# The attention stage of a macaron block: eight bodies written out, or a loop of hardware iterations

## The chip, the cores and the metric

The kernel runs on one core of a Trainium2 chip. TensorE (PE) multiplies, VectorE (DVE) and ScalarE (ACT) do elementwise work, GpSimd (POOL) does some masks, and SyncE (SP) issues the DMAs. Each engine has its own stream of instructions, and the engines wait for one another through semaphores. The time is device microseconds (us) of one execution, lower is better. The kernel before takes 1709.43 us, the median of 3 runs (1708.03 to 1710.48).

## The reference

The input is x of 2 x 2048 tokens by 256 features. Three layers follow one another, each added to x: half a feed-forward layer, causal attention with 16 heads of 16 features, and the same half feed-forward layer again. Each takes a layer norm of x as its input.

```python
x = x + 0.5 * ffn(layernorm(x), k0, k1, k2, s0, s1, s2)
x = x + attn(layernorm(x), w_q, w_k, w_v, w_o, b_o)
x = x + 0.5 * ffn(layernorm(x), k0, k1, k2, s0, s1, s2)
# attn: scores = q @ k.T / 4, keys after the query set to -1e9, softmax over the keys, @ v, @ w_o.T + b_o
# ffn:  h = relu(s0 * [x, -x] @ W0) * 2;  h = relu(s1 * h @ W1) * 2;  s2 * h @ W2, with W of +1 and -1
```

## The kernel before

The program has three stages. **Stage A** runs over eight chunks of 512 tokens: layer norm, the first feed-forward layer, and the projections q, k and v, which go to DRAM. **Stage C** runs over the same chunks: output projection and second feed-forward layer. In both stages the engines run chunks 1 to 6 or so in loops of the hardware (`pe.Fori(1, NCH - 1)` at lines 1015 and 1366 for TensorE, 868 for VectorE in stage A): one copy of the instructions, a counter in a register, and a branch back at the end. What a wait compares with is then worked out in a register.

**Stage B**, which the change is about, is attention. The 16 heads are taken in 8 pairs for each of the 2 batches. Two pairs make a *body* (`BODY_PAIRS = 2`), and there are 8 bodies (`BODIES`). Within a body the order is fixed by tables (`PV_POINTS`, `OWN_POINTS`, `AHEAD_POINTS`), the same in each body. A pair has 20 steps (`STEPS`), a step has four blocks of scores:

- TensorE computes a block of transposed scores into one of three PSUM banks (`scores`, line 1180), after ACT has emptied the bank (semaphore `exp_done`).
- ScalarE takes the exponential into `probs` (line 1141), after TensorE is done (`st_ready`) and the slot of `probs` is free (`pv_done`).
- GpSimd zeroes what lies above the diagonal (line 1096). TensorE multiplies the four blocks of a step with v three steps later (`products`, line 1199), 8 matmul records for 4 blocks, as the operands are 32 bit wide.
- Beside this, TensorE and VectorE work out the row maxima for later steps: `pe_item` (line 567, with a mask at 571) and a reduction by `dve_item` (line 586). A "turn" (lines 575 and 599) transposes finished maxima, and SyncE copies them as extra rows of q (line 605, semaphore `rows_in`).
- SyncE loads the next pair (17 DMAs, lines 302 to 304) and stores results (line 1050).

Before the change, stage B is a Python loop on every engine, so all eight bodies stand in the program one after the other with constants in their waits. Bodies 0 and 7 differ from the others a little (`first`, `last`), bodies 1 to 6 are alike. The program of the five engines is fetched from DRAM while it runs: the profile shows this as queues of kind "instruction".

Of the kernel before, what the change touches and what calls it, by code (L numbers as in the profile page):

```python
# [50 lines left out]
BODIES = BATCH * PAIRS // BODY_PAIRS  # L51
# [196 lines left out]
def build(nc, x, w_q, w_k, w_v, w_o, b_o, k0, k1, k2, s0, s1, s2, out):  # L248
# [8 lines left out]
    with ExitStack() as top:  # L257
# [780 lines left out]
        with ExitStack() as st:  # L1038
# [7 lines left out]
            @block.sync  # L1046
            def _(sp):
                def store(pair, n, i):
                    wait(sp, se.ctx_done, n + 1)
                    sp.dma_start(ctx_scr[bass.ds(pair, 1), :, i * CH:(i + 1) * CH].rearrange("o p n -> (o p) n"),  # L1050
                                 ctx_out[:, i % 2, :]).then_inc(ctx_st[i % 2], 16)

                def body(it, last):
                    for u in range(BODY_PAIRS):
                        pair = it * BODY_PAIRS + u
                        base = pair * S_USES + len(AHEAD)
                        turns = [(b, x[1], use) for step in schedule(u, last and u == 1) for b, x, use in step if x[0] == "turn"]
                        order = [turns[0], "load", 0, 1, turns[1]] + turns[2:3] + [2] + turns[3:4] + [3]
                        for x in order:
                            if x == "load":  # L1060
                                wait(sp, se.pv_done, pair * STEPS)
                                if last and u == 1:
                                    load_ctx(sp, 0, 0)
                                else:
                                    load_pair(sp, 1 - u, pair + 1)
                                continue
                            if last and u == 1 and x == QCH - 2:
                                wait(sp, sc.ctx_n, 1)
                                load_ctx(sp, 0, 1)
                            if isinstance(x, int):  # L1070
                                store(pair, pair * QCH + x, x)
                            else:
                                sp_rows(sp, x[0], x[1], base + x[2])

                sp_rows(sp, 0, 1, AHEAD.index(("turn", 1)))
                sp.wait_ge(sa.qk_st, NCH * 128)
                sp.wait_ge(sa.v_st, NCH * 64)
                for it in range(BODIES):
                    body(it, it == BODIES - 1)
                for sem in ctx_st:  # L1080
                    sp.wait_ge(sem, 8 * BATCH * PAIRS * QCH)

            @block.gpsimd
            def _(pool):
                def body(it):
                    for g, (u, s) in enumerate(body_steps):
                        if not diagonal(s):
                            continue
                        i = chunk_of[s]
                        for par in range(2):  # L1090
                            kb, _, c0 = step_slots(s)[2 * par]
                            w = (kb - TPC * i + 1) * P - c0
                            pool.wait_ge(se.exp_done, it * EXPS + 4 * g + 2 * par + 2)
                            pool.sem_inc(se.gate_pool, 1)
                            view = probs[:, g % P_SLOTS, 2 * par:2 * par + 2, c0:c0 + w]
                            nc.gpsimd.affine_select(out=view, in_=view, compare_op=ALU.is_ge, fill=0.0,  # L1096
                                                    base=c0 - (kb - TPC * i) * P, pattern=[[0, 2], [1, w]],
                                                    channel_multiplier=-1).then_inc(se.mask_done, 1)

                for it in range(BODIES):  # L1100
                    body(it)

            @block.vector
            def _(dve):
                for n in range(len(EARLY), len(AHEAD)):
                    dve_early(n)

                def body(it, last):
                    for u in range(BODY_PAIRS):
                        pair = it * BODY_PAIRS + u  # L1110
                        for step in schedule(u, last and u == 1):
                            for buf, x, use in step:
                                i = x[1] if x[0] == "turn" else x[1] // TPC
                                owner = pair if buf == u else pair + 1
                                dve_item(buf, x, pair * S_USES + len(AHEAD) + use, (len(AHEAD) + use) % 2, owner * QCH + i)

                for it in range(BODIES):
                    body(it, it == BODIES - 1)

            @block.scalar  # L1120
            def _(act):
# [29 lines left out]
                                evacuate(n)  # L1151

                body(0, first=True)
                for it in range(1, BODIES - 1):
                    body(it)
                body(BODIES - 1, last=True)

# [1 line left out]
            def _(pe):  # L1159
# [64 lines left out]
                            products(g)  # L1224

                body(0, first=True)
                for it in range(1, BODIES - 1):
                    body(it)
                body(BODIES - 1, last=True)

# [163 lines left out]
```

## Time and profile before

| what | before |
|---|---|
| time, median of 3 | 1709.43 us |
| the profiled execution, own time | 1709.43 us |
| its span in the profile | 1707.7 us |
| granted TensorE clock, mean | 0.993 |
| stage A, about | 0 to 475 us |
| stage B, about | 475 to 1324 us |
| stage C, about | 1324 to 1708 us |

The page of the profile gives, in its parts: the busy time of each engine; the span in 40 slices; the DMA queues; the chain of work that ended last; the costliest groups; and the DMA issues with their time to landing. The stretches (windows) give the same busy times for any part of the span. The timeline lists instructions in order of time. The profile models the end of a matmul, so two matmuls in a row may overlap in it by some 0.17 us. Register instructions and branches are not listed in these views.

### The profile page before, as it was taken

Reading aid. Unit: us, or ns where it says so; the run is one execution under the profiler, and the core shown is the slowest. Engines: PE = TensorE matmul, PEld = TensorE weight load, DVE = VectorE, ACT = ScalarE, POOL = GpSimd, SP = SyncE. Lnnn points to the kernel's source line nnn. Section 1 sums busy time; section 2 is a strip of 40 time slices with the busy share of each in tenths; the row PEclk is TensorE's granted clock in tenths of the full one; section 3 lists DMA queues with packets and bytes.
Section 4 is the critical chain, followed back from the end, with each engine's and each line's share of the span. In section 5 each row is a group of like instructions: output and inputs, shape, how many; then the busy total and the mean of one; then the engine's idle time right before and its main releaser. Section 6 shows DMA issues by size and latency. Waiting matters only on the chain.

```text
span 1707.7 us, 27320 instructions
## 1 busy us (share of the span) xinstructions
PE 1659.0 (97%) x9872; PEld 691.0 (40%) x9872; DVE 1161.7 (68%) x1746; ACT 957.3 (56%) x1703; POOL 158.9 (9%) x310
## 2 busy tenths in 40 slices
PE   6899999999999999999999999999999799999998
PEld 3455555555522222222222222222222355555554
DVE  6535553455578888888888888888886666666632
ACT  2223322232278888888888888888888222222221
POOL 4100000000011110111101111011111000000000
PEclk9999999999999999999999999999999899999999
DMA  5011013110132012220122201222113111113000
GB/s 169 0 50 50 3 46 86 49 49 0 50 100 53 30 50 63 57 63 24 46 63 57 62 30 41 63 57 63 37 38 120 56 50 50 49 49 108 14 11 15
DMA packets 115731, 88.50 MB, mean 52 GB/s; under 512 B 76081, under 2 KB 95153, under 8 KB 115633
## 3 DMA queue, kind: packets, MB, share of 16 engines
q1 hardware_dynamic: 115632, 87.20, 18.3%
q8 instruction: 61, 1.00, 0.2%
q14 instruction: 38, 0.30, 0.1%
HBM read 49.15 MB, written 37.75 MB: 51 GB/s over the span
## 4 chain that ended last, share of the span: by engine, by line
PE 94%; DVE 3%; DMA 1%; SPq 1%; ACT 0%; issue 0%; DVEq 0%
PE ffn_mm L399 25%; PE ffn_mm L1180 17%; PE ffn_mm L1199 16%; PE ffn_mm L387 7%; PE ffn_acc L415 7%; PE ffn_acc L567 5%; PE ffn_tr L567 5%; PE ffn_mm L664 3%; PE ffn_tr L571 2%; PE ffn_acc L676 2%; PE ffn_acc L487 1%; PE ffn_tr L374 1%; PE ffn_acc L571 1%; DVE qk L1259 1%; DMA qk<-ctx_scr 1%; DVE ln_xn L366 1%
## 5 line engine op out<-in xcount | busy, mean ns | idle before, releaser
L1141 ACT ACTIVATE probs<-ffn_mm,exp_scale 128x512 f32<-128x512 f32 (+3 forms) x1280 | 714.0, 637 | 113.1 <-PE ffn_mm L1180 105.4
L586 DVE TENSOR_REDUCE m_part<-ffn_acc 128x2 f32<-128x1024 f32 (+1 forms) x314 | 351.3, 1119 | 73.9 <-PE ffn_acc L567 38.3
L399 PE MATMUL ffn_mm<-ffn_h1h,w 128*128 128x512 f16 x1024 | 389.4, 380 | 7.4 <-DVE ffn_h2l L452 7.4
L1180 PE MATMUL ffn_mm<-qk 66*128 66x512 f16 (+7 forms) x1280 | 386.6, 356 | 4.9 <-ACT probs L1141 4.9
L399 PE MATMUL ffn_mm<-ffn_h1l,w 128*128 128x512 f16 x1024 | 389.4, 380 | 0.0
L586 DVE TENSOR_REDUCE m_part<-ffn_tr 128x2 f32<-128x1024 f32 (+3 forms) x326 | 328.2, 1007 | 43.5 <-PE ffn_tr L571 29.0
L1199 PE MATMUL ffn_mm<-probs,v 128*32 128x512 f32 (+3 forms) x2560 | 312.6, 545 | 0.3
L445 ACT ACTIVATE ffn_h2h<-ffn_mm 128x512 f16<-128x512 f32 x128 | 76.2, 598 | 309.2 <-PE ffn_mm L399 294.7
L1180 PEld LDWEIGHTS ffn_mm<-qk 66*128 66x128 f16 (+1 forms) x1280 | 103.6, 97 | 290.8 <-ACT probs L1141 234.3
L452 DVE SCALAR_TENSOR_TENSOR ffn_h2l<-ffn_mm,ffn_h2h 128x512 f16<-128x512 f32 x128 | 86.3, 688 | 191.3 <-ACT ffn_h2h L445 191.3
L1096 POOL TENSOR_SCALAR_AFFINE_SELECT probs<-probs 128x256 f32<-128x256 f32 (+1 forms) x256 | 109.2, 427 | 759.5 <-ACT probs L1141 759.4
L445 ACT ACTIVATE ffn_h1h<-ffn_mm 128x512 f16<-128x512 f32 x128 | 76.5, 598 | 139.1 <-PE ffn_mm L387 139.1
L399 PEld LDWEIGHTS ffn_mm<-ffn_h1h,w 128*128 128x128 f16 x1024 | 100.4, 98 | 125.3 <-DVE ffn_h2l L452 7.9
L399 PEld LDWEIGHTS ffn_mm<-ffn_h1l,w 128*128 128x128 f16 x1024 | 100.4, 98 | 118.1 <-issue 1.4
L567 PE MATMUL ffn_acc<-qk 64*128 64x512 f16 (+1 forms) x628 | 116.4, 367 | 3.6 <-DVE m_part L586 2.8
L415 PE MATMUL ffn_acc<-w,ffn_h2h 128*128 128x256 f16 x512 | 113.8, 273 | 0.3 <-DVE ffn_h2l L452 0.3
L415 PE MATMUL ffn_acc<-w,ffn_h2l 128*128 128x256 f16 x512 | 113.7, 273 | 0.0
L567 PE MATMUL ffn_tr<-qk 64*128 64x512 f16 (+3 forms) x652 | 113.2, 343 | 0.2 <-DVE m_part L586 0.2
L452 DVE SCALAR_TENSOR_TENSOR ffn_h1l<-ffn_mm,ffn_h1h 128x512 f16<-128x512 f32 x128 | 88.6, 692 | 34.9 <-ACT ffn_h1h L445 34.5
L387 PE MATMUL ffn_mm<-ffn_xh,w 128*128 128x512 f16 x256 | 99.0, 387 | 3.4 <-DVE ffn_xl L431 2.4
L387 PE MATMUL ffn_mm<-ffn_xl,w 128*128 128x512 f16 x256 | 98.8, 386 | 0.0
L1199 PEld LDWEIGHTS ffn_mm<-probs,v 128*32 128x32 f32 x2560 | 50.7, 108 | 78.8 <-issue 56.1
(95 smaller groups left out, 1080.0 us busy)
## 6 DMA issues: line engine op xcount, KB each, us to landing
qk<-qk_scr SPq DMA_DIRECT2D x256, 64.0 KB, 2.9
ctx_scr<-ctx_out SPq DMA_DIRECT2D x64, 256.0 KB, 2.4
qk<-ctx_scr SPq DMA_DIRECT2D x64, 256.0 KB
v_scr<-v_pad SPq DMA_DIRECT2D x32, 256.0 KB, 2.9
v<-v_scr SPq DMA_DIRECT2D x16, 512.0 KB, 4.9
x_res<-L_attn_x SPq DMA_DIRECT2D x8, 512.0 KB, 3.9
qk_scr<-qk_hi SPq DMA_DIRECT2D x32, 128.0 KB, 1.8
qk_scr<-qk_lo SPq DMA_DIRECT2D x32, 128.0 KB, 1.8
```

The costliest lines, as they stand in the source:

```text
L387: ins = nc.tensor.matmul(f.mm[:, m % 4, :], w0[:, kt, m * P:(m + 1) * P], part[:, kt, :], start=(kt == 0 and part is f.xh), stop=(kt == DT ...
L399: ins = nc.tensor.matmul(f.mm[:, m % 4, :], w1[:, kt, m * P:(m + 1) * P], part[:, kt, :], start=(kt == 0 and part is f.h1h), stop=(kt == H ...
L415: ins = nc.tensor.matmul(f.acc[:, t // 2, t % 2 * D:(t % 2 + 1) * D], part[:, kt, t * P:(t + 1) * P], w2[:, kt, :], start=(kt == 0 and par ...
L445: nc.scalar.activation(dst[:, m, :], f.mm[:, m % 4, :], ACT.Relu).then_inc(hi, 1)
L452: nc.vector.scalar_tensor_tensor(out=dst[:, m, :], in0=f.mm[:, m % 4, :], scalar=0.0, in1=src[:, m, :], op0=ALU.max, op1=ALU.subtract).the ...
L567: ins = nc.tensor.matmul(s_ps[slot][:, h, 0:w], q_part(u, h, HEAD_ROWS[h], slice(t * P, (t + 1) * P)), k_part(u, h, HEAD_ROWS[h], slice(r ...
L571: ins = nc.tensor.matmul(s_ps[slot][:, h, w - P:w], ident_mask[:, :], mask[:, :], start=False, stop=True)
L586: nc.vector.tensor_reduce(m_part[u][:, t, :, r], s_ps[slot][:, :, 0:w], AX.X, ALU.max).then_inc(sb.s_done, 1)
L1096: nc.gpsimd.affine_select(out=view, in_=view, compare_op=ALU.is_ge, fill=0.0, base=c0 - (kb - TPC * i) * P, pattern=[[0, 2], [1, w]], chan ...
L1141: nc.scalar.activation(probs[:, g % P_SLOTS, j, c0:CH], st_ps[bank(k)][:, c0:CH], ACT.Exp, scale=exp_scale[:, 0:1]).then_inc(se.exp_done, 1)
L1180: nc.tensor.matmul(st_ps[bank(k)][:, c0:CH], k_part(u, h, rows, slice(kb * P, (kb + 1) * P)), q_part(u, h, rows, slice(i * CH + c0, (i + 1 ...
L1199: ins = nc.tensor.matmul(ctx_ps[row:row + 32, c0:CH], v_buf[u][:, kb, h * 32:(h + 1) * 32], probs[:, g % P_SLOTS, j, c0:CH], start=start, ...
```

## The change

Stage B of each engine becomes a hardware loop. The instructions of a body stand once and are run again with another counter.

- TensorE, ScalarE and SyncE keep bodies 0 and 7 as they are and run bodies 1 to 6 in a loop: six iterations, so five branches back.
- VectorE and GpSimd run bodies 0 to 6 in a loop: seven iterations, six branches back.

```diff
@@ block.sync @@
-                for it in range(BODIES):
-                    body(it, it == BODIES - 1)
+                body(0, False)
+                with sp.Fori(1, BODIES - 1) as it:
+                    body(it, False)
+                body(BODIES - 1, True)
@@ block.gpsimd @@
-                for it in range(BODIES):
+                with pool.Fori(0, BODIES - 1) as it:
                     body(it)
+                body(BODIES - 1)
@@ block.vector @@
-                for it in range(BODIES):
-                    body(it, it == BODIES - 1)
+                with dve.Fori(0, BODIES - 1) as it:
+                    body(it, False)
+                body(BODIES - 1, True)
@@ block.scalar @@
                 body(0, first=True)
-                for it in range(1, BODIES - 1):
+                with act.Fori(1, BODIES - 1) as it:
                     body(it)
                 body(BODIES - 1, last=True)
@@ block.tensor @@
                 body(0, first=True)
-                for it in range(1, BODIES - 1):
+                with pe.Fori(1, BODIES - 1) as it:
                     body(it)
                 body(BODIES - 1, last=True)
```

In the built program the following stands in one body of the loop, before and after. A register instruction works out the value of a wait; a waiting instruction of its own (an "event semaphore") is needed where one instruction would have to wait for two semaphores. TensorE's matmuls with their weight loads are 1424 instructions of a body in both.

| engine | instructions of a body before | in the loop after | of these, on registers |
|---|---|---|---|
| TensorE | 1424 + 122 waiting = 1546 | 1817 | 288, and the branch |
| ScalarE | 216 | 377 | 204, and the branch |
| VectorE | 120 | 218 | 105, and the branch |
| GpSimd | 64 | 98 | 33, and the branch |
| SyncE | 58 | 104 | 45, and the branch |

TensorE at the end of body 1 and the start of body 2, before. `ffn_mm<-qk` is a block of scores, `ffn_acc<-qk` and `ffn_tr<-qk` are items for the row maxima, `ffn_mm<-probs,v` are products:

```order
L567 MATMUL ffn_acc<-qk 128x512 [waits b_s_done]
L567 MATMUL ffn_acc<-qk 128x512
L567 MATMUL ffn_tr<-qk 128x384 [waits b_s_done]
L567 MATMUL ffn_tr<-qk 128x384
L571 MATMUL ffn_tr<-mask,ident_mask 128x128 x2
L1180 MATMUL ffn_mm<-qk 128x128 [waits b_exp_done]
L1199 MATMUL ffn_mm<-probs,v 32x512 [waits b_exp_done]
L1199 MATMUL ffn_mm<-probs,v 32x512 x3
L1180 MATMUL ffn_mm<-qk 128x128 [waits b_exp_done]
L1180 MATMUL ffn_mm<-qk 128x512 [waits b_exp_done,b_rows_in]
L1180 MATMUL ffn_mm<-qk 128x512 [waits b_exp_done]
```

The end of the loop of TensorE after the change, at the same place (lines are numbered 4 higher there):

```order
L567 MATMUL ffn_acc<-qk 128x512
L245 REGISTER_ALU
L567 MATMUL ffn_tr<-qk 128x384 [waits b_s_done]
L567 MATMUL ffn_tr<-qk 128x384
L571 MATMUL ffn_tr<-mask,ident_mask 128x128 x2
L245 REGISTER_ALU
L1184 MATMUL ffn_mm<-qk 128x128 [waits b_exp_done]
L1203 MATMUL ffn_mm<-probs,v 32x512 [waits b_exp_done]
L1203 MATMUL ffn_mm<-probs,v 32x512 x3
L245 REGISTER_ALU
L1184 MATMUL ffn_mm<-qk 128x128 [waits b_exp_done]
L1231 REGISTER_ALU
L1231 COMPARE_AND_BRANCH
```

The matmuls and their order are the same. Between them stand register instructions, and behind the last score stands the branch back to the start of the loop.

ScalarE at the end of body 1 and the start of body 2, before (`probs<-ffn_mm` is an exponential):

```order
L1141 ACTIVATE probs<-ffn_mm,exp_scale 128x256 [waits b_st_ready,b_pv_done]
L1141 ACTIVATE probs<-ffn_mm,exp_scale 128x256 [waits b_st_ready]
L1141 ACTIVATE probs<-ffn_mm,exp_scale 128x128 [waits b_st_ready] x2
L1141 ACTIVATE probs<-ffn_mm,exp_scale 128x512 [waits b_st_ready,b_pv_done]
L1141 ACTIVATE probs<-ffn_mm,exp_scale 128x512 [waits b_st_ready] x3
```

ScalarE at the start of the loop after the change:

```order
L1158 ISA
L245 ISA [waits b_pv_done]
L1145 ACTIVATE probs<-ffn_mm,exp_scale 128x512 [waits b_st_ready]
L245 REGISTER_ALU
L1145 ACTIVATE probs<-ffn_mm,exp_scale 128x512 [waits b_st_ready]
L245 REGISTER_ALU
L1145 ACTIVATE probs<-ffn_mm,exp_scale 128x512 [waits b_st_ready]
```

`ISA` is several register operations in one instruction. Before, the first exponential of a step was preceded by an instruction that waits for `st_ready`, and itself waited for `pv_done`; now a register instruction waits for `pv_done`, and the exponential itself waits for `st_ready`.

## Rows read from the trace of the kernel before

**Rows 1.** Page, part 1: busy us (share) xinstructions.

```profile
PE 1659.0 (97%) x9872; PEld 691.0 (40%) x9872; DVE 1161.7 (68%) x1746; ACT 957.3 (56%) x1703; POOL 158.9 (9%) x310
```

**Rows 2.** Page, part 4: the chain that ended last, by engine.

```profile
PE 94%; DVE 3%; DMA 1%; SPq 1%; ACT 0%; issue 0%; DVEq 0%
```

**Rows 3.** Stretches: an iteration of stage A, bodies 1, 2 and 7, others.

```profile
core 0: us, PE busy (x) PEld busy (x) DVE busy (x) ACT busy (x) POOL busy (x), PEclk, DMA share, GB/s
188.82:242.47 53.65, 53.65 (x274) 29.72 (x272) 26.32 (x61) 15.98 (x26) 2.83 (x4) 1.00 0.14 39
583.60:689.40 105.80, 105.52 (x713) 30.26 (x714) 87.93 (x113) 92.17 (x168) 13.49 (x32) 1.00 0.20 51
689.40:795.30 105.90, 105.62 (x717) 30.35 (x714) 88.03 (x113) 92.17 (x168) 13.49 (x32) 1.00 0.21 51
400.00:475.60 75.60, 70.71 (x353) 35.66 (x352) 44.10 (x88) 19.31 (x30) 5.55 (x8) 1.00 0.15 43
```

**Rows 4.** Timeline of TensorE, 686 to 692 us: start, us, what.

```profile
687.59 0.39 PE L567 MATMUL ffn_acc<-qk 64*128 64x512 f16 x2
687.82 0.33 PE L567 MATMUL ffn_tr<-qk 64*128 64x384 f16 x2
688.08 0.28 PE L571 MATMUL ffn_tr<-mask,ident_mask 128*128 128x128 f16 x2
688.20 0.22 PE L1180 MATMUL ffn_mm<-qk 66*128 66x128 f16 x1
688.35 1.06 PE L1199 MATMUL ffn_mm<-probs,v 128*32 128x512 f32 x8
689.35 0.45 PE L1180 MATMUL ffn_mm<-qk 128*128 128x128 f16 x2
690.04 0.39 PE L1180 MATMUL ffn_mm<-qk 128*128 128x512 f16 x1 [0.24 <-ACT probs L1141]
```

**Rows 5.** Timeline of ScalarE, 685.5 to 692 us.

```profile
687.22 1.61 ACT L1141 ACTIVATE probs<-ffn_mm,exp_scale 128x384 f32<-128x384 f32 x4 [0.28 <-PE ffn_mm L1180]
689.62 2.83 ACT L1141 ACTIVATE probs<-ffn_mm,exp_scale 128x128 f32<-128x128 f32 x5 [0.79 <-PE ffn_mm L1180]
```

**Rows 6.** DMA queues, bodies 1 to 6 (583.6 to 1218.6 us).

```profile
q8 instruction: 36, 0.59, 0.4%
q14 instruction: 20, 0.16, 0.1%
```

**Rows 7.** DMA queues, 188.82 to 242.47 us (stage A): all queues.

```profile
DMA packets 5312, 2.10 MB, mean 39 GB/s; under 512 B 4288, under 2 KB 5312, under 8 KB 5312
q1 hardware_dynamic: 5312, 2.10, 14.2%
```

**Rows 8.** Chain of work, whole span: start, us, what.

```profile
181.92 6.91 PE ffn_mm L387 x32
188.82 10.36 PE ffn_mm L399 x48
1668.73 27.63 PE ffn_mm L399 x128
```

**Rows 9.** DMA issues: KB each, us to landing.

```profile
qk<-qk_scr SPq DMA_DIRECT2D x256, 64.0 KB, 2.9
qk_scr<-qk_hi SPq DMA_DIRECT2D x32, 128.0 KB, 1.8
s_in<-L_ffn_s SPq DMA_DIRECT2D x3, 0.5 KB, 5.0
```

**Rows 10.** Waits, bodies 1 to 6: us, times, longest.

```profile
ACT probs L1141 <- PE ffn_mm L1180: 76.3, 156, 1.0
POOL probs L1096 <- ACT probs L1141: 554.1, 192, 17.6
SPq L605 <- DVE m_row L599: 233.2, 36, 11.2
```

**Rows 11.** Timeline of VectorE in stage A around its branch back.

```profile
252.41 2.16 DVE L366 TENSOR_SCALAR ln_xn<-x_res,ln_mv,ln_rstd 128x256 f32 x4
254.50 1.87 DVE L452 SCALAR_TENSOR_TENSOR ffn_h2l<-ffn_mm,ffn_h2h 128x512 f16<-128x512 f32 x3
```

**Rows 12.** Timeline of TensorE at the start of stage C.

```profile
1334.54 1.97 PE L374 MATMUL ffn_tr<-ident,ln_xn 128*128 128x128 f32 x8 [8.35 <-DVE ln_xn L366]
1338.95 0.61 PE L387 MATMUL ffn_mm<-ffn_xh,w 128*128 128x512 f16 x1 [2.44 <-DVE ffn_xl L431]
1341.82 0.38 PE L387 MATMUL ffn_mm<-ffn_xl,w 128*128 128x512 f16 x1
1342.04 0.38 PE L387 MATMUL ffn_mm<-ffn_xh,w 128*128 128x512 f16 x1
```

## The prediction

> **What bounds the kernel now.** I read the page first: TensorE is busy 97% of the span [rows 1] and makes 94% of the chain that ended last [rows 2]. The change touches stage B alone, so I read that stage by stretches. A body takes 105.8 us, with 105.52 us of TensorE busy, 92.17 of ScalarE and 87.93 of VectorE, all at granted clock 1.00; the next body repeats this within 0.1 us [rows 3]. TensorE's ends are modelled, so 105.52 is not the array at its peak, but it leaves only 0.28 us a body in which an idle gap is seen. ScalarE has 13.6 us free a body, VectorE 17.9. Time that TensorE loses at any point is therefore lost to the kernel, and time that another engine loses counts only where TensorE has run out of work that it may do.
>
> **The sum against which I work.** The profiled execution took 1709.43 us, 1.7 us more than its span, and is the median of the runs too. Bodies 1 to 6, six times 105.8 us, are 635 us of it. Bodies 0 and 7 and stages A and C keep their instructions on TensorE.
>
> **Part 1: register instructions.** TensorE gets 276 single register instructions a body (and 12 fused ones) and loses 18 waiting ones. Do they delay the array? No row shows a dense mix of them in stage B, so I take bounds. The nearest row is stage A, where TensorE already runs a loop with its waits in registers: 48 matmuls of L399 take 10.36 us there, 0.216 us each, and 128 of them in the last chunk, with constants and no loop, take 27.63 us, again 0.216 [rows 8]. A difference of zero is the lower end. For the upper end I count what the array does while a register instruction is handled: TensorE issues a pair of instructions in 0.06 us at its fastest here (L571 at 688.08, its second matmul and L1180 within 0.12 us [rows 4]), so an instruction costs at most 0.03 us of issue, and 1817 of them make 55 us of a body of 105.8. Before, 1546 made 46. There is cover twice over on average. If one in ten of the 276 stood where the array is empty, that would be 28 x 0.03 = 0.8 us a body, 5 us in six. I take zero, by the nearest row, and keep 5.
>
> ScalarE gets 201 single ones. An exponential takes 0.57 us of its engine at full load (from 687.22 on, four smaller ones in 1.61 us [rows 5]), and the register instruction for the next wait can be handled meanwhile. If all 168 activations of a body lost 0.03 us, that is 5 us against 13.6 us free, covered. VectorE's reductions take over 1 us each and it has 17.9 us free. GpSimd waits 554.1 us of the six bodies for ScalarE, and SyncE 233.2 us for VectorE [rows 10]: both have room. SyncE's loads now have their addresses in registers, 17 DMAs behind which a turn's rows (L605) queue; with an average of 233.2 / 36 = 6.5 us that SyncE waits ahead of such rows, 17 x 0.1 us fit in. Nothing for these, by their free time.
>
> **Part 2: the branch back, when the target is at hand.** In stage A, L387 ends the iteration and L399 begins the next. L387 starts at 181.92, lasts 6.91, and L399 goes on at 188.82 [rows 8]: no gap at all, and TensorE is busy 53.65 of the 53.65 us of an iteration [rows 3]. VectorE's branch lies between L366 (252.41, 2.16 us) and L452 at 254.50 [rows 11]: no gap either. The sequencer is ahead of the engine there, which is the cover. In stage B the same cover is smaller. The last instruction on which TensorE must be held up is the item whose matmuls start at 687.82. Behind it come 28 instructions up to the branch, at most 28 x 0.03 = 0.84 us, so the branch is reached by 688.66, while the array has work until the first score of the next body: the second of the two that start at 689.35 [rows 4], at 689.42. That leaves at least 0.76 us of cover. So with the target at hand a branch costs nothing, and part 2 is zero.
>
> **Part 3: the branch back, when the target is gone.** This is the term that decides. The program comes in packets over its own queues. In the six bodies, queue 8 moved 36 packets, 0.59 MB [rows 6]: 16 KB each. Six bodies of 1546 TensorE instructions are 9276, and 9276 / 36 = 258 for a packet, so queue 8 is TensorE's, a packet holds 256 instructions of 64 bytes, and six come in each body. Queue 14 moved 20 of 8 KB [rows 6], 128 instructions, for the others: (216 + 120 + 64 + 58) x 6 / 128 = 21. Each packet is fetched once, in order, ahead of use. In stage A, an iteration of TensorE (274 matmuls and 272 loads, with waits about 570 instructions, 2.2 packets [rows 3]) runs without one packet of queue 8 or 14 [rows 7]. So a loop that spans 3 packets stays in the engine's memory, even though it was followed by more.
>
> After the change, TensorE's loop is 1817 instructions: 7.1 packets, so it touches 8 or 9, three times as many as any loop shown here. If the memory keeps fewer than these plus the one fetched ahead, the start of the loop is gone when the branch is taken, and TensorE must wait for a fetch from DRAM. I can bound such a fetch only from the other DMAs. The fastest lands in 1.8 us (128 KB, a store), the loads of q and k in 2.9 us, and the slowest small one in 5.0 us [rows 9]. I take 2.9, as it is a load of the same order of size in the same stage. With the 0.76 us of cover, a branch loses 2.9 - 0.8 = 2.1 us of TensorE (1.0 with 1.8; 4.2 with 5.0). There are five: 10.5 us (5 to 21). It isn't made up later, since 0.28 us a body is all the room there is.
>
> ScalarE's loop is 377 instructions, 2.9 packets of 8 KB, so it touches 3 or 4; its branch can miss too. Its last four exponentials of the body are handed out early: by 687.7 it can be at the branch, the second of the four from 687.22 on. A fetch of 2.9 us ends at 690.6, and TensorE's first score of the next body comes at 689.42 + 2.1 = 691.5. So it lies behind TensorE's. The same goes for VectorE, 1.7 packets, GpSimd and SyncE, under one: they are no longer than what stage A keeps. Price zero, unless TensorE does not miss (below).
>
> The page "Runtime: NRT & Kernel Launch" of the Trainium skill, section "Instruction fetch mechanics", says that prefetch is purely sequential, and that a taken branch whose target is not in the current window of two pages forces a fetch before execution goes on. Taken literally, stage A's TensorE loop, which spans three packets, would fetch in every iteration, and the trace shows none there [rows 7]: the trace disagrees on the two pages. The same section gives TensorE a memory of 2048 instructions and the others 512; by it the loops of 1817 and 377 would fit as such, and the result would be that of rival B.
>
> **The sum.** 1709.4 + 0 (registers) + 0 (branches as such) + 10.5 (five fetches) = 1719.9 us, slower by 0.6%. I say 1719.5, leaning a little to the lower ends. Own range of this case: 1714 to 1730.
>
> **Rivals.** About 3.4 us (0.2%) is what a measurement of this kernel can tell from no change.
>
> A is the forecast above, chance 0.64.
>
> B: all loops stay at hand. For it speaks that no loop here has ever fetched again; against it that TensorE's would have to keep 8 or 9 packets where only 3 are shown. It costs nothing: 1709.4 us, 1708.5 to 1711. Queue 8 would show some 25 packets fewer. Chance 0.20.
>
> C: TensorE's loop stays, ScalarE's doesn't. ScalarE would be back at 690.6 where the first exponential of the next body is due at about 689.9 (one of 0.38 us before it, from 689.62 [rows 5]); 0.7 us late five times is 3.5: 1713 us. Chance 0.05.
>
> D, the other side, faster: ScalarE's first exponential of each step had an extra waiting instruction for `st_ready` ahead of it, which is gone. ScalarE waited for a score 156 times in six bodies, 76.3 us [rows 10]. If each wait ended 0.05 us sooner, 7.8 us would come back, at most, 1701.6 us; it decides only if TensorE is really held up by ScalarE although it shows 0.28 us idle a body, and it must give over 0.6 us a body to be seen, and B must hold as well. About half of it, 1705.5. Chance 0.05.
>
> E: more than one fetch per branch in series, or the clock. After 8.35 us without work and 2.44 more, TensorE's matmuls started 2.87 / 7 = 0.41 us apart between 1338.95 and 1341.82, and 0.22 after that [rows 12]: the level of 1.2 GHz, about 1.4 us lost. In the stretch of 400 to 475.6 us, with 4.9 us idle in all, the clock held at 1.00 [rows 3]. A stall of 2 us should leave it alone; if not, five times 3.5 is 17.5: 1727 us, and with two fetches in series 1734. Chance 0.06.
>
> **How the numbers follow.** Slower by over 0.2%: A, E, and half of C, 0.72. Same: B and half of C, 0.22. Faster: D and a little of B, 0.06. The predicted time is A's, 1719.5. The range takes in most of B's upper half down to 1709 and A up to 1728: low 1709, high 1728.
>
> **What would show it.** Right, step by step: TensorE's queue of instructions has about as many packets in bodies 1 to 6 as before or more (36 before); in five places some 105 us apart the timeline of TensorE shows a gap of 1 to 4 us between the last score of a body and the first of the next, put down to issue and not to another engine; within a body the period is 105.8 us as before. Wrong: a body that is longer all along (then part 1 has the wrong price), no gap and few packets (B), a gap that starts with ScalarE (C), or a body under 105.2 us (D).

## The result: 24.8 us slower, outside the range

The changed kernel took 1733.57 us (median of 4 runs, 1733.23 to 1737.15) where the kernel before took 1708.73 (1707.39 to 1710.48) beside it: ratio 1.0153, interval 1.0137 to 1.0169. The forecast was 1719.5, range 1709 to 1728. The direction and the place of the loss were as forecast; the forecast size, 10.5 us of fetches, is less than half of what came.

The page of the profile after (span 1730.6 us), parts 1, 3, 4 and one group of part 5:

```profile
PE 1669.8 (96%) x9872; PEld 691.9 (40%) x9872; DVE 1161.4 (67%) x1746; ACT 959.1 (55%) x1703; POOL 159.8 (9%) x310
...
q8 instruction: 77, 1.26, 0.3%
...
PE 93%; DVE 3%; DMA 1%; issue 1%; SPq 1%; ACT 0%; DVEq 0%
...
L1184 PE MATMUL ffn_mm<-qk 66*128 66x512 f16 (+7 forms) x1280 | 389.5, 358 | 17.8 <-issue 14.1
```

The same 9872 matmuls are busy for 10.8 us longer than in [rows 1]: some of them ran slower. The chain has "issue" at 1% where [rows 2] has 0%: 14.1 us ahead of score matmuls in which TensorE waited for nothing that the profile shows. Queue 8, which brings TensorE's instructions, moved 52 packets in bodies 1 to 6 (583.6 to 1241.6 us), 36 in [rows 6]:

```profile
q8 instruction: 52, 0.85, 0.6%
```

The changed kernel by stretches (us, then busy us of each engine, and the granted clock): body 0, bodies 1 to 3, and at the end 6.8 us at the first branch.

```profile
core 0: us, PE busy (x) PEld busy (x) DVE busy (x) ACT busy (x) POOL busy (x), PEclk, DMA share, GB/s
475.02:580.84 105.82, 103.73 (x690) 30.03 (x689) 88.98 (x114) 91.75 (x166) 13.08 (x31) 1.00 0.23 57
580.84:690.19 109.35, 106.06 (x714) 30.32 (x714) 88.57 (x113) 92.72 (x169) 13.88 (x33) 0.99 0.18 50
690.19:801.37 111.18, 108.33 (x712) 30.47 (x713) 87.96 (x112) 92.53 (x168) 13.48 (x32) 0.97 0.18 49
801.37:911.34 109.97, 107.33 (x713) 30.37 (x713) 87.96 (x112) 92.53 (x168) 13.48 (x32) 0.98 0.18 50
...
689.05:695.88 6.83, 5.69 (x20) 1.02 (x21) 2.36 (x2) 2.64 (x4) 1.03 (x2) 0.50 0.01 4
```

Each body runs from its first score to the next body's. The first looped one, which has no branch ahead of it, ends with the first taken branch and is 3.5 us longer than the 105.83 of before; the next two are 5.4 and 4.1 longer, and their mean clock is 0.97 and 0.98, where [rows 3] have 1.00. The last row begins inside the gap at the first branch: 0.50, the level of 1.2 GHz.

TensorE's timeline at that branch, after:

```profile
686.95 0.23 PE L1184 MATMUL ffn_mm<-qk 128*128 128x128 f16 x1
690.19 1.03 PE L1184 MATMUL ffn_mm<-qk 66*128 66x512 f16 x2 [3.01 <-issue]
691.16 0.61 PE L567 MATMUL ffn_acc<-qk 64*128 64x512 f16 x2
691.70 0.61 PE L1184 MATMUL ffn_mm<-qk 66*128 66x512 f16 x1
```

In [rows 4] the first score of the next body is the second of the two that start at 689.35 and follows without a gap (the one behind it, at 690.04, has 0.24 us), and 512 columns take 0.39. Here the array stands for 3.01 us ahead of that first score, and what follows takes 0.61. The trace's record of the branch instruction itself starts at 686.19 and lasts 3.73 us; the other four last 3.53, 3.33, 3.59 and 3.48, while the branches of stage A last 0.21 to 0.24. An instruction packet of queue 8 started at 687.19, 1.00 us after the branch, and took 1.44 us: the target had to be fetched. The branch ended 1.3 us after that packet, so the transfer itself is under half of it.

From the starts of the bodies the loss comes apart as follows. The five edges (from the last score of a body to the first of the next) have 3.18, 2.97, 2.77, 3.04 and 2.92 us more than before: 14.9. Behind them, matmuls at the half clock cost 2.03, 1.03, 2.34, 1.08 and 2.41 us (the fall lasted 6.8, 3.4, 6.8, 3.4 and 6.8 us): 8.9. And every body is 0.33 us longer all along: 2.0 in six. That is 25.8. Body 0 gives back 2.1, because the profiled execution of before had a fall of the clock there and this one has none, and the stretches ahead of body 0 and from body 7 on give back 0.8: 22.9, the difference of the spans (1730.6 - 1707.7).

### The profile page after: what moved, and what is told of

It is laid out like the page before. It is cut to its first block, busy times and chain, and to the rows that moved or that the text cites. A ratio compares the mean times of both kernels' runs of the same rounds, so it can differ in the third digit from the quotient of the medians.

```text
span 1730.6 us, 31369 instructions
## 1 busy us (share of the span) xinstructions
PE 1669.8 (96%) x9872; PEld 691.9 (40%) x9872; DVE 1161.4 (67%) x1746; ACT 959.1 (55%) x1703; POOL 159.8 (9%) x310
## 3 DMA queue, kind: packets, MB, share of 16 engines
q8 instruction: 77, 1.26, 0.3%
## 4 chain that ended last, share of the span: by engine, by line
PE 93%; DVE 3%; DMA 1%; issue 1%; SPq 1%; ACT 0%; DVEq 0%
PE ffn_mm L399 25%; PE ffn_mm L1184 17%; PE ffn_mm L1203 16%; PE ffn_mm L387 7%; PE ffn_acc L415 6%; PE ffn_acc L567 5%; PE ffn_tr L567 5%; PE ffn_mm L664 3%; PE ffn_tr L571 2%; PE ffn_acc L676 2%; PE ffn_acc L487 1%; PE ffn_tr L374 1%; PE ffn_acc L571 1%; DVE qk L1263 1%; DVE m_part L586 1%
## 5 line engine op out<-in xcount | busy, mean ns | idle before, releaser
L1184 PE MATMUL ffn_mm<-qk 66*128 66x512 f16 (+7 forms) x1280 | 389.5, 358 | 17.8 <-issue 14.1
```

What stands on the lines that cost most here:

```text
L1184: nc.tensor.matmul(st_ps[bank(k)][:, c0:CH], k_part(u, h, rows, slice(kb * P, (kb + 1) * P)), q_part(u, h, rows, slice(i * CH + c0, (i + 1 ...
```

## The experiments

Where a time is given, "before" is the kernel before in the same set of runs.

**TensorE alone in a loop, and the other four alone.** The first kernel has only the last hunk of the change (TensorE), the second has all the others.

> Only TensorE runs bodies 1 to 6 in a hardware loop; the other four engines keep the eight bodies written out. Theory F (TensorE's own branch misses its code, and the clock falls behind the stall): all of the loss stays, since each of the five branches costs 3.0 us of stall and 1.1 to 2.3 us at the lower clock: 1730 to 1736 us. Rival O (branches of the other engines add up or must coincide): clearly less, under 1722. Rival R (register instructions on all engines): about a third of it, under 1720.

> The change on ScalarE, VectorE, GpSimd and SyncE, while TensorE keeps the eight bodies written out. Theory F: ScalarE misses too (2.5 us from its branch to its next instruction in the changed kernel), but that is hidden behind work of TensorE: 1707 to 1711 us, no gap of TensorE at the ends of bodies. Rival O: 1714 or more. Rival D of the prediction (the first exponential of a step is handed out sooner): under 1705.

TensorE alone: 1733.64 us against 1711.16, ratio 1.0133 (1.0116 to 1.0150). Its waits in bodies 1 to 6 are the same 14.1 us, five times, put down to issue. TensorE's loop makes nearly the whole loss by itself.

The other four: 1726.66, ratio 1.0094 (1.0077 to 1.0111). I had expected no loss, and there are 15.5 us. TensorE's timeline in that kernel, 797 to 804 us:

```profile
799.18 0.39 PE L567 MATMUL ffn_tr<-qk 64*128 64x512 f16 x2
801.18 0.39 PE L1184 MATMUL ffn_mm<-qk 128*128 128x512 f16 x1 [1.62 <-ACT probs L1145]
801.50 1.62 PE L1203 MATMUL ffn_mm<-probs,v 128*32 128x512 f32 x8
803.06 0.60 PE L567 MATMUL ffn_acc<-qk 64*128 64x512 f16 x2
```

and ScalarE's:

```profile
797.79 0.37 ACT L1145 ACTIVATE probs<-ffn_mm,exp_scale 128x128 f32<-128x128 f32 x1 [0.79 <-PE ffn_mm L1184]
800.44 2.42 ACT L1145 ACTIVATE probs<-ffn_mm,exp_scale 128x512 f32<-128x512 f32 x4 [2.29 <-issue]
```

ScalarE's branch (recorded at 797.86) misses too, and its first exponential comes after 2.29 us without work. TensorE has three score banks; with these full it waits 1.62 us for the first to be read. Then the clock falls as it did behind TensorE's own gaps: 0.60 us for 512 columns. The two losses do not add up in the whole change, since TensorE's gap covers ScalarE's. There ScalarE's timeline at the first edge is

```profile
690.84 1.27 ACT L1145 ACTIVATE probs<-ffn_mm,exp_scale 128x512 f32<-128x512 f32 x2 [3.25 <-PE ffn_mm L1184]
```

ScalarE's next register instruction came at 689.83, so it was back 0.4 us before TensorE (690.19), and then it waited for TensorE's score.

**Which of the four it is.** ScalarE alone in the loop, and then VectorE, GpSimd and SyncE without it:

```
-                for it in range(1, BODIES - 1):
+                with act.Fori(1, BODIES - 1) as it:
                     body(it)
```

> ScalarE alone in a loop (six bodies), the other four engines written out. In the run with all but TensorE looped, ScalarE's branch at 797.86 us was followed by 2.4 us without work, TensorE's score matmul at 801.18 waited 1.62 us for an exponential, and matmuls ran at the half clock for 3.4 us behind it. Theory S, ScalarE's branch makes all of that run's loss: 1.7 us x 5 of TensorE standing plus 1.4 to 1.8 us x 4 at the half clock, about +15; 1726 (1723 to 1729), and every taken branch of ScalarE followed by over 2 us without an exponential. Rival M, the miss needs the other looped engines' packets beside it (they fetch at the same edges), so that ScalarE alone loses little: 1709 to 1714.

> VectorE, GpSimd and SyncE in loops, TensorE and ScalarE written out. Theory S: their branches have their targets at hand (VectorE 0.29 us from branch to next register instruction, GpSimd 0.23 in the run of the whole change), so nothing is lost: 1710 (1706 to 1714), the same as the kernel before. Rival M: one of the three misses with ScalarE's queue unchanged, or the loops' register instructions on VectorE (67% busy) delay the row maxima: 1715 or more.

ScalarE alone: 1723.31 against 1710.77, ratio 1.0088 (1.0066 to 1.0110). Its stretches, bodies 2 to 4:

```profile
688.61:796.18 107.57, 105.63 (x714) 30.30 (x714) 87.97 (x113) 92.17 (x168) 13.49 (x32) 1.00 0.20 51
796.18:905.28 109.10, 107.16 (x714) 30.45 (x714) 87.97 (x113) 92.17 (x168) 13.49 (x32) 0.98 0.20 50
905.28:1014.31 109.03, 107.16 (x714) 30.47 (x714) 87.96 (x113) 92.18 (x168) 13.49 (x32) 0.98 0.19 50
```

The first of these has the 1.7 us of standing alone (105.83 + 1.7), the next two have 1.5 us of half clock besides. The clock fell at three of the five edges. TensorE's waits for ScalarE sum to 10.0 us in bodies 1 to 6 of this kernel (12 waits, up to 1.8); in the kernel before they are 1.5 us (6 waits, up to 0.2). Queue 14, which brings the instructions of the engines other than TensorE, moved 38 packets from 583 to 1240 us, where [rows 6] have 20 for the same bodies:

```profile
q14 instruction: 38, 0.31, 0.2%
```

So ScalarE's miss makes 12.5 of the 15.5 us of the run with four loops, and needs no other engine; one more fall of the clock there, and VectorE's loop (next run), are of the size of the rest. Body 1 of this kernel, which has ScalarE's register instructions and no taken branch ahead of it, takes 105.83 us (582.78 to 688.61), as before: rival D of the prediction, an earlier start of each step's first exponential, gains nothing.

The three: 1712.63, ratio 1.0013 (1.0001 to 1.0026), barely told from no change by its time. The trace is sharper. A body of that kernel:

```profile
794.40:900.56 106.16, 105.89 (x714) 30.28 (x714) 88.00 (x113) 92.17 (x168) 13.44 (x32) 1.00 0.19 51
```

against 105.83 in the next two kernels (away from the one branch), where these three engines are written out. The 0.33 us come in four steps of about 0.08, each at an item of TensorE that follows VectorE's cast of a maximum row out of the same bank. VectorE's wait for TensorE now sits on a register instruction of 0.045 us, and the cast starts 0.09 us after that instruction's start; where VectorE is written out the cast itself has the wait.

**Registers without a branch, and one branch instead of five.** TensorE's six bodies in a loop of one iteration (meant to have all its register instructions and no branch taken), and in a loop of two iterations of three bodies. The edit of the first:

```
-                for it in range(1, BODIES - 1):
-                    body(it)
+                with pe.Fori(0, 1) as k:
+                    for n in range(6):
+                        body(k * 6 + (n + 1))
```

> TensorE alone changed: bodies 1 to 6 stand one after the other inside a hardware loop of a single iteration, so that all waits compare with registers as in the changed kernel but no branch is taken. Theory F with 0.34 us a body for register instructions (read from body 1 of the changed kernel, which has no taken branch ahead of it): 1709 to 1712 us, clock 1.00 in bodies 1 to 6. Rival R (registers are the cost): 1716 or more.

> TensorE alone changed: a hardware loop of two iterations with three bodies in each, so one branch is taken where the changed kernel takes five. Theory F: 1709 to 1712 for registers as above, plus one time 4.1 to 5.3 us: 1713.5 to 1717. Rival R: the same as with one iteration. Rival (the price grows with the length of the loop, since more must be fetched again before work goes on): 1719 or more.

One iteration: 1709.94, ratio 0.9998 (0.9987 to 1.0010), and a body takes 105.83 us:

```profile
686.72:792.55 105.83, 105.55 (x713) 30.27 (x714) 87.96 (x113) 92.15 (x168) 13.49 (x32) 1.00 0.21 51
```

But this run tests no register instructions, as its bodies have none. The page of its profile counts 27323 instructions in all, the page of before 27320, and the trace has the 122 waiting instructions of before in the body and not one on registers. With a single iteration the waits were built as constants again. The run with two iterations has them (28935 instructions; 275 or 276 single ones on registers and 9 to 12 fused ones in each body of TensorE). Its two bodies ahead of the branch, and its last:

```profile
578.86:684.70 105.84, 105.56 (x715) 30.30 (x714) 87.97 (x113) 92.14 (x168) 13.49 (x32) 1.00 0.21 51
684.70:790.53 105.83, 105.55 (x713) 30.30 (x714) 87.97 (x113) 92.15 (x168) 13.49 (x32) 1.00 0.21 51
...
1113.40:1219.23 105.83, 105.56 (x713) 30.30 (x714) 87.97 (x113) 92.15 (x168) 13.49 (x32) 1.00 0.20 51
```

So TensorE's register instructions cost nothing that the trace can show; the 0.34 us a body that I had expected of them is VectorE's 0.33. The time of this kernel, two iterations: 1713.43, ratio 1.0014 (1.0001 to 1.0028), 2.3 us. That is just under the expected 1713.5 to 1717. The profiled execution has the one gap (2.73 us, the branch recorded with 3.34) and the half clock behind it for 6.8 us, 5.4 us in all over the two bodies at it (108.72 and 108.31 instead of 105.83), so the mechanism is there; but the ten runs span 1709.7 to 1718.3, and before's 19 span 1706.2 to 1716.1. Part of the scatter is traced below; the difference of the medians is the less certain figure here.

**Is it the standing or the fetch that brings the clock down?** Nothing is looped; TensorE's queue gets additions to an unused semaphore at its body edges:

```
+                    if it > 1:
+                        for _ in range(15 * (it - 1)):
+                            pe.sem_inc(se.idle, 1)
                     body(it)
+                for _ in range(90):
+                    pe.sem_inc(se.idle, 1)
                 body(BODIES - 1, last=True)
```

> Nothing looped. TensorE's queue gets additions to an unused semaphore at the edges of its bodies: 15, 30, 45, 60, 75 and 90 of them ahead of bodies 2, 3, 4, 5, 6 and 7, and no fetch that the kernel before does not have. An addition is bounded by 0.05 us (the duration of TensorE's semaphore instruction in the trace) and 0.16 us (the distance of two of them behind waits), less the 0.8 us by which the queue runs ahead: stalls of 0, 0.7, 1.5, 2.2, 3.0 and 3.7 us at the one, 1.6 to 13.6 at the other. Theory K, the clock falls because the array stood still, whatever the cause: each stall of about 1.6 us or more is followed by matmuls at the half clock for 3 to 7 us and costs 1 to 2.4 us on top of itself, and the shorter ones leave the clock at full. Rival N, the fall belongs to the fetch or to the branch: the clock stays at full behind all six stalls, and each edge costs the stall alone. Time: about 1723 by the short price with K (11 of stalls, 4 times 1 to 2.4 of clock), 1760 by the long one.

It took 1761.11 us (1710.77 before); fifteen additions more make the gap 2.2 to 2.5 us longer, so each takes about 0.15, the upper of the two prices. The first two gaps, in TensorE's timeline:

```profile
686.29 0.59 PE L1181 MATMUL ffn_mm<-qk 66*128 66x512 f16 x2 [1.37 <-ACT probs L1142]
...
797.10 1.01 PE L1181 MATMUL ffn_mm<-qk 66*128 66x512 f16 x2 [3.71 <-issue]
```

and the stretches behind the first, and at the second and the last:

```profile
687.50:690.90 3.40, 3.40 (x14) 0.47 (x13) 2.10 (x2) 1.79 (x3) 1.03 (x2) 0.50 0.00 0
690.95:697.00 6.05, 6.05 (x46) 1.74 (x45) 5.34 (x8) 5.21 (x11) 0.82 (x2) 1.00 0.11 41
796.70:803.50 6.80, 6.40 (x26) 1.35 (x30) 2.82 (x3) 2.83 (x5) 1.03 (x2) 0.50 0.00 1
1257.50:1271.10 13.60, 4.30 (x16) 0.76 (x16) 2.36 (x2) 2.64 (x4) 0.64 (x2) 0.50 0.00 0
```

The clock falls at all six gaps, at the first behind it and at the others before TensorE works again (1.37, 3.71, 5.99, 8.44, 10.65 and 12.86 us; the profile's naming of ScalarE at the first is the last semaphore seen, while the additions are what stood in the queue). No branch is taken, and queue 8 moves 62 packets in the whole run where the kernel before moves 61. The first two falls cost 1.1 and 2.3 us on top of the gaps. So the fall needs no fetch and no branch: it follows the standing. I had expected a stall under about 1.6 us to leave the clock alone, and the one of 1.37 did not.

**How long a loop may be.** In stage A, TensorE's loop of one chunk is made one of two or of three chunks:

```
-                with pe.Fori(1, NCH - 1) as c:
-                    chunk(c)
+                with pe.Fori(0, 3) as k:
+                    for n in range(2):
+                        chunk(k * 2 + (n + 1))
```

> Nothing of the attention stage is looped. The first stage's TensorE loop, one chunk in six iterations in the kernel before (about 3 packets of 16 KB of instructions, and no packet of q8 while it runs), holds two chunks in three iterations: about 1140 instructions, 4.5 packets; two taken branches. Theory W, what counts is how many packets lie between a jump and its target: 4.5 may still stay. Then q8 has no packet in the second and third iteration, no branch of TensorE lasts longer than 0.24 us, and the time is that of before, 1711 (1706 to 1716). Rival V, a loop stays only up to about three packets: both branches last over 3 us, TensorE stands some 3 us at each, the clock falls behind each, 1717 to 1721.

> The same with three chunks in two iterations: about 1710 instructions, 6.7 packets, one taken branch (the attention loop that missed has 7.1 packets). Theory W with a limit between 6.7 and 7.1 packets: at hand, time of before. Theory W with a limit between 4.5 and 6.7: the branch lasts over 3 us, some 5 us of loss with the clock behind it, 1714 to 1717 by one time that scatters by 5. The length of the branch and the packets of q8 decide, not the time.

Two chunks, the DMA queues of 190 to 400 us, all of them:

```profile
q1 hardware_dynamic: 23824, 9.97, 17.9%
q14 instruction: 1, 0.01, 0.0%
```

and three chunks, 188 to 404 us:

```profile
q1 hardware_dynamic: 23824, 9.97, 17.3%
q8 instruction: 11, 0.18, 0.4%
q14 instruction: 1, 0.01, 0.0%
```

With two chunks (4.5 packets) TensorE fetches nothing in the second and third iteration, its branches last 0.24 and 0.22 us and the time is 1707.2 (one run). With three (6.7 packets) queue 8 moves 11 packets, nine of them after the branch started, and the branch lasts 3.85 us (1712.59 us, one run); TensorE's queue was 1.5 us ahead there, so the array stood for 2.2:

```profile
239.56 0.38 PE L387 MATMUL ffn_mm<-ffn_xl,w 128*128 128x512 f16 x1
242.14 0.39 PE L399 MATMUL ffn_mm<-ffn_h1h,w 128*128 128x512 f16 x1 [2.20 <-DVE ffn_h1l L452]
```

The name given here is not the cause either: VectorE's last instruction of that name ended at 241.30, the branch at 241.85. The clock stayed at 1.00 behind this gap. So the longest loop of TensorE that stays lies between 4.5 and 6.7 packets of 16 KB. For the others, VectorE's loop (1.7 packets of 8 KB) stayed and ScalarE's (2.9) did not. The Trainium skill, "Runtime: NRT & Kernel Launch", section "Instruction fetch mechanics", gives TensorE a memory of 2048 instructions (8 packets) and the others 512 (4 packets of 8 KB), filled in order. In these traces the starts of a loop of 1817 and of one of 377 were gone, so such sizes fit only if a part of the memory holds what is fetched ahead, which no run tests; its sentence on a window of two pages does not fit TensorE's 4.5 packets.

**Two versions that beat both kernels.** Reading where the clock falls led to the start of the last stage: there [rows 12] show TensorE standing 8.35 and 2.44 us. VectorE's reciprocal for chunk 1 (6.54 us) stood ahead of chunk 0's normalization. It was cut in four (`second_start` makes both sums and the first quarter, `invert` one quarter, `second_end` the last quarter and the product; their definitions are left out here):

```
                     if isinstance(c, int) and c == 0:
-                        normalize(1)
+                        second_start()
                     dve_ln_finish(ln3, c, f.sem.t_ps)
...
                 add_attention(0)
+                invert(1)
+                invert(2)
                 dve_x(f, 0)
+                second_end()
```

> Written out as before; only VectorE's order at the start of the last stage differs. There TensorE stood 8.35 us (1326.2 to 1334.54) and then 2.44 us, and its clock fell for 10.2 us behind that. VectorE's 6.54 us reciprocal for chunk 1 stood ahead of chunk 0's normalization, for which ScalarE's root was ready at 1325.85. The reciprocal is cut in four: one quarter (1.64 us) ahead of the normalization, two in the 3.12 us in which VectorE waits for ScalarE's copy, the last and the product (2.9 us) in the 2.61 us behind it. Theory K: chunk 0 starts 1332.1 - 1326.0 = 6 us sooner, and with a shorter gap the clock falls for less; 5 to 8 us faster, 1704 (1702 to 1706) where before has 1711. Rival R, the quarters do not fit the gaps and push the hidden layers back: 2 to 4 us faster. Rival Q, TensorE's next wait is for the attention rows of chunk 1 or for a store, and swallows the gain: within 1 us of before.

1704.34 against 1710.77, ratio 0.9966 (0.9952 to 0.9980). The first gap is 2.13 us, the second 3.32:

```profile
1327.44 1.09 PE L374 MATMUL ffn_tr<-ident,ln_xn 128*128 128x128 f32 x8 [2.13 <-DVE ln_xn L366]
1331.85 0.61 PE L387 MATMUL ffn_mm<-ffn_xh,w 128*128 128x512 f16 x1 [3.32 <-DVE ffn_xl L431]
```

Then matmuls on data of no use, 32 in all, were put into the remaining gaps: 21 there (shown) and 11 at the start of the attention stage (left out, with two waits that moved ahead of them):

```
+        def filler(bank, n):
+            for _ in range(n):
+                nc.tensor.matmul(fa.mm[:, bank, :], w1[:, 0, 0:P], w1[:, 1, 0:CH], start=True, stop=True)
...
+                filler(0, 8)
                 turn(0)
+                filler(0, 13)
                 pe_l0(f, 0, l0_free(0))
```

> The cut reciprocal of the last run, which was 6.4 us faster, and matmuls on data of no use in places where TensorE stood: 3 and 5 ahead of the last early units, 2 and 1 ahead of two units of the first body (the clock fell for 0, 6.8 or 13.7 us behind these gaps from run to run, up to 3 us of loss), 8 ahead of the last stage's first transposes (2.13 us of standing) and 13 behind them (3.32 us); each 0.215 us at the full clock, results overwritten unread. Theory K: without the standing the clock stays at full through 470 to 500 and 1325 to 1345; 2 to 4 us faster than the cut reciprocal alone, and less scatter: 1701 (1699 to 1703). Rival L, the clock falls all the same, since what stands between the matmuls is little and the fall has another cause: 1704 to 1706. Rival X, the added matmuls lie in the way of work that was ready: up to 3 us slower than the cut alone, 1707.

1698.27 (1697.54 to 1700.09) against 1710.68, ratio 0.9930 (0.9916 to 0.9943): 12 us, and 0.7 us under the range that I expected. Against the cut reciprocal alone it is about 6 us; between the two profiled executions, the stretch from the end of stage A through body 0 is 3.4 us shorter and the stretch from body 7 on 2.2. The kernel before, at the two places:

```profile
470.00:500.00 30.00, 26.18 (x140) 8.42 (x138) 22.63 (x27) 21.02 (x37) 3.49 (x8) 0.89 0.48 123
1320.00:1345.00 25.00, 13.59 (x76) 5.64 (x77) 16.15 (x19) 9.46 (x18) 2.86 (x4) 0.80 0.28 104
```

and the filled one:

```profile
470.00:500.00 30.00, 28.40 (x169) 10.41 (x168) 24.79 (x28) 22.59 (x41) 3.48 (x8) 1.00 0.52 126
1320.00:1345.00 25.00, 23.82 (x131) 10.55 (x131) 19.22 (x27) 10.45 (x19) 3.21 (x4) 1.00 0.22 78
```

At both places the clock, 0.89 and 0.80 before, is now 1.00. At the second it fell in the profiled execution of every version that is not filled; at the first in some of them only, so there two filled executions say less. The start of the attention stage also explains a part of the scatter: in the profiled executions of kernels that are alike up to there, the clock behind those small gaps (0.55 to 1.26 us) fell for 0, 6.8 or 13.7 us and made body 0 longer by 0, 2.5 or 3.0 to 3.1 us. The nineteen runs of before beside the first experiments lie 10 us apart, so more than this scatters. The filled version's five runs lie within 2.6 us; before's nine beside it within 4.1.

The last run puts GpSimd's and SyncE's loops, the part of the change that should be free, into this version:

> The version with the cut reciprocal and the filling matmuls (1698.3 where before had 1710.7), with GpSimd's and SyncE's bodies looped as in the change; VectorE, ScalarE and TensorE written out. In the run with VectorE, GpSimd and SyncE looped, a body took 106.16 us instead of 105.83; the 0.33 us came in four steps of 0.08, each where a TensorE matmul follows VectorE's cast of a maximum row, and VectorE's cast had two register instructions of 0.045 us between its wait and its start. Theory T, those two instructions are the 0.33 us: without VectorE's loop a body takes 105.83 us again and the time is 1698.3 (1697 to 1700). Rival U, the 0.08 us come from SyncE (whose row transfers follow the cast) or from GpSimd's masks: bodies of 106.16 us, 1700.5 (1699.5 to 1702.5).

1700.18 (1698.00 to 1701.14) against 1709.07, ratio 0.9941 (0.9929 to 0.9954), an interval that overlaps the one without the loops. The median lies 0.2 us above the range that I gave theory T and within rival U's; with before at 1709.07 here and 1710.68 there, such a difference decides nothing, and the body does:

```profile
687.72:793.54 105.82, 105.55 (x715) 30.28 (x714) 88.01 (x113) 92.02 (x168) 13.43 (x32) 1.00 0.19 51
```

The 0.33 us are gone with VectorE's loop, so GpSimd and SyncE are cleared and theory T holds as far as the engine goes. It named two register instructions between wait and cast; the trace shows one. That this one is the 0.33 us fits (0.09 us from its start to the cast's, four times a body: 0.35) and was not tested by itself.

## Why the prediction missed

- **Where the loss is: right.** TensorE fetches the head of its loop again at each of five branches; the gaps are at the body edges, put down to issue, and queue 8 moves 52 packets where 36 were.
- **The price of a fetch: too small.** The step "a branch loses 2.9 - 0.8 = 2.1 us" took the landing time of a data load. The branch lasts 3.3 to 3.7 us here, and 2.8 to 3.2 of it are lost: 14.9 us in place of 10.5. This was within the bounds kept (5 to 21). A mis-sized term, and the smaller half of the miss.
- **The clock: the step that failed.** Rival E said "A stall of 2 us should leave it alone", from a stretch with 4.9 us idle in small pieces, and gave the clock 0.06 together with two fetches in series; the sum has nothing for it. The clock fell at all five edges, 8.9 us. The stall was 3 us and not 2, but the margin would not have saved the step: 1.4 us of standing brought it down in the ladder, and 1.6 to 1.8 at three of five edges with ScalarE looped alone and at four of five with the four engines looped. It stood as a rival with a chance far too small; its price, 1.4 us a time or 7.0, was near the 8.9, and its sum of 1727 is still 6.6 us short, since it keeps the 10.5 for the fetches and has nothing for VectorE. And the evidence stood in the profile: in the profiled execution of before the clock fell in body 0, behind gaps of at most 1.26 us. I had looked at the stretch that ends ahead of it.
- **ScalarE's miss: right in this kernel by luck, and wrong as rival C.** It misses and is hidden behind TensorE's, but with 0.4 us to spare (back at 689.83, TensorE at 690.19) where the working has 0.9: ScalarE reaches its branch about 2 us later than taken, and TensorE's longer gap makes up for it. But alone its price was put at 0.7 us a branch, 3.5 in all; it is 1.7 us of standing and the clock on top, 12.5 us in all. The step that failed is "by 687.7 it can be at the branch": the record has ScalarE's branch only behind its last exponential (797.86 behind 797.79 in the run with four loops; 687.29 behind 687.22 in the changed kernel). In [rows 5] that exponential is the first of the group at 689.62, 2 us after the 687.7 of the prediction.
- **Register instructions on TensorE: right, zero,** by the bodies of the run with two iterations. On VectorE the step "by their free time" failed: 17.9 us free a body do not help an instruction that stands between a wait and the work for which TensorE waits. 0.33 us a body, 2 us in six. "A body that is longer all along" stood among the signs of being wrong, and it came.
- **Rival B, all loops stay: refuted,** though a loop of 4.5 packets, longer than any shown before, does stay. **Rival D, an earlier exponential:** nothing gained, body 1 with ScalarE looped alone takes 105.83 us.

## What to carry over

Before rolling code up, count each engine's instructions between the jump and its target against what that engine is seen to keep (here TensorE somewhere from 4.5 to 6.7 packets of 16 KB, the others from 1.7 to 2.9 of 8 KB), and do it for every engine that TensorE waits on, not for TensorE alone. Price a gap of TensorE by its length and by the matmuls behind it at the half clock; and look for such falls in the kernel as it stands: filling its gaps gave about 6 us beyond the cut reciprocal. Register instructions count where they stand between a wait and the work behind it, however idle the engine is.

## What the runs showed of the hardware

- A taken branch of TensorE with its target at hand lasts 0.21 to 0.24 us, one whose target is gone 3.3 to 3.9; ScalarE's miss delays its next work by 2.3 us.
- TensorE's granted clock fell to the half for 3.4 to 13.7 us behind or within a gap of the array, with a fetch or without. It is not the length of one gap alone: a gap of 2.20 us in stage A and one of 1.67 at the first edge with ScalarE looped left it at 1.00, one of 1.37 in the ladder did not, and the small gaps at the start of the attention stage do it in some executions only. What decides that stays open.
- An addition to a semaphore in TensorE's queue took 0.15 us in a row of them, three times the 0.05 us that its record shows.
- With a register instruction between VectorE's wait for TensorE and its cast, the cast starts 0.09 us after that instruction's start; some 276 of them a body in TensorE's own queue cost nothing (105.83 us a body with them in the run of two iterations, 105.83 without).
